# Graph attention in one program: 64 columns of edges looked up on TensorE, the rest gathered straight into the scans' tile

## The chip, the core and the metric

The kernel runs on one core of a Trainium2 chip. A core has TensorE (matmuls into PSUM), VectorE, ScalarE, GpSimd (POOL) and SyncE (SP); they run apart and meet at semaphores. Tiles lie in SBUF, 128 partitions wide; tables lie in HBM and move by DMA, which SyncE, ScalarE and GpSimd issue. Indirect DMAs, which gather or scatter rows by an index for each partition, are issued by GpSimd. The metric is the device time of one execution in microseconds; lower is better.

## What is computed

Four residual blocks follow each other on x (3125 x 256): a quaternion graph convolution, a mixture of four dense experts gated by graph attention, an edge attention, and a sparse mixture of sixteen experts. The change lies in the second block, which the reference computes so (cut):

```python
h = (x_flat @ W_gat).reshape(M, HEADS, NUM_EXPERTS)          # 4 heads x 4 features
a_src = (h * att_src).sum(-1); a_dst = (h * att_dst).sum(-1)
e = leaky_relu(a_src[src] + a_dst[dst], 0.2)                 # 32768 edges and a loop per node
ee = exp(e - segment_max(e, dst)[dst])
alpha = ee / segment_sum(ee, dst)[dst]
agg = segment_sum(h[src] * alpha, dst)                       # -> scores -> top 2 of 4 gates
for ei in range(NUM_EXPERTS):                                # every expert on every row
    hh = gelu(x @ W1[ei] + b1[ei])
    out = out + g[..., None] * (hh @ W2[ei] + b2[ei])
```

Here x has 3125 rows after a layer norm, W1 is 256 x 512 and W2 512 x 256 for each expert, all in f32. The experts' rows don't depend on the attention: only the gates g do, which are applied later.

## The kernel before

The program is written by hand, engine by engine, in phases. A phase is a block in which each engine has its own list of instructions; it ends in a barrier of all engines, and semaphores carry every dependency inside it. Nothing reorders the lists: an engine that waits holds back all that stands behind. The nodes are laid as 25 tiles of 128 rows (NT; node t*128+p stands in partition p of tile t), five groups of five tiles (NG, GT).

The 32768 edges have been sorted by destination in an earlier phase. They stand as 128 partitions x 256 columns (NJ2), a partition holding 256 edges in a row, with src2 and dst2 their ends and keep2 and pen2 marking where a destination's run begins. gnn0_dense, the phase that ends the first block, also makes dst2 and these marks, in a chain on VectorE (sorted_keys) that stands ahead of its first sums.

Then a layer norm phase makes XNT0, the normalised x transposed, and HG, 24 numbers per node: 16 features and room for two times four scores. gat_phase follows, two phases in itself.

The first (L1474 to L1515) multiplies HG by the attention vectors, stores HG to the table h_tab, clears the table adst_tab, and scatters each node's destination score to the place of its first edge (L1512, 25 indirect DMAs on GpSimd).

The second (L1533 to L1681) does two things at once. The edge part: GpSimd copies 16 columns of src2 to iS and gathers h_tab's row for each edge, a column of 128 edges with each DMA (L1547, 256 of them, in two buffers hs of 16). VectorE moves each 16 columns into feat and score (L1566, L1567); after the last it scans the 256 columns for running maxima (L1575), forms the exponents' arguments AE, has ScalarE take the exponent (L1657), multiplies the features by it (L1584) and scans sums into ST (L1586, L1589), which SyncE stores as gat_tab (L1676) for merge_phase. The expert part: 20 steps (STEPS), five row groups for each of four experts. up(n) is 16 matmuls of 128x320 into psH (L1606), gelu(n) four GELUs on ScalarE (L1633), down(n) 20 matmuls of 128x256 into psY (L1617), whose rows ScalarE copies to Ye (L1652) and SyncE stores to ye_tab (L1672). TensorE's order is up(n+1), down(n). The exponent stands in ScalarE's list after step EXP_AT:

```python
EXP_AT = STEPS - 3
...
if n == EXP_AT:
    act.wait_ge(args, 1)
    a.activation(flat, flat, ACT.Exp).then_inc(exps, 1)
```

merge_phase, router_phase, gate_phase and add_experts_phase then use gat_tab and ye_tab. ScalarE also clears a table for the last block (disp_tab) in five pieces beside the first three steps.

Of the kernel before, what the change touches and what calls it, by code (L numbers as in the profile page):

```python
# [22 lines left out]
I32 = mybir.dt.int32  # L23
# [100 lines left out]
def table_rows(tab):  # L124
    return tab.rearrange("(t p) f -> p t f", p=P)


def bass_gnn_moe_kernel(nc, x, src, dst, edge_weight, g0_w1, g0_w2, g0_gamma, g0_beta, f0_wgat,
# [50 lines left out]
    with top:  # L179
# [939 lines left out]
        def sorted_keys(block, sb, ps, sem, first, key_out, keep, pen, cont):  # L1119
# [9 lines left out]
            psG, psS = ps("psG", [P, 512]), ps("psS", [P, 512])  # L1129
            iotas, chain, hots, gridded, totals, summed, stepped, shifted = (  # L1130
# [5 lines left out]
            def on_vector(dve):  # L1136
# [15 lines left out]
                dve.sem_inc(hots, 1)  # L1152
                dve.wait_ge(gridded, 1)
# [11 lines left out]
                run_flags(dve, c, steps, nextf, T, keep, pen, cont, tmp)  # L1165

            def on_tensor(pe):
                pe.wait_ge(hots, 1)
                for h in range(NT):
                    ins = nc.tensor.matmul(psG[:, 0:T], hot_row[:, h, :], hot_col[:, h, :], start=(h == 0), stop=(h == NT - 1))  # L1170
                ins.then_inc(gridded, 1)
                pe.wait_ge(totals, 1)
                nc.tensor.matmul(psS[:, 0:1], upper[:, :], total[:, :], start=True, stop=True).then_inc(summed, 1)
                pe.wait_ge(stepped, 1)
                nc.tensor.matmul(psS[:, 1:2], shift[:, :], steps[:, 0:1], start=True, stop=True).then_inc(shifted, 1)
            return on_vector, on_tensor


        def gnn0_dense(H, gam, bet, first, key_out, keep, pen, cont):
            ctx, sb, ps, sem = phase()  # L1180
            with ctx:
# [15 lines left out]
                with nc.Block() as block:  # L1197
                    keys_on_vector, keys_on_tensor = sorted_keys(block, sb, ps, sem, first, key_out, keep, pen, cont)

                    @block.sync  # L1200
                    def _(sp):
# [5 lines left out]
                        for g in range(2, NG):  # L1207
                            sp.wait_ge(added, g - 1)
                            load(g)

# [249 lines left out]
        EXP_AT = STEPS - 3  # L1460
        ye_tab = [dram(f"ye_tab{e}", [NP, D]) for e in range(E0)]

        def gat_phase(HG, self_score, XNT, b1T, tails):

            H, F, W = 4, 16, 24
            ctx, sb, ps, sem = phase()
            with ctx:
                att = sb("att", [P, 2, F])
                prod = sb("prod", [P, NT, F])
                zeros = sb("zeros", [P, NJ2 * H])  # L1470
                b1r, psB = sb("b1r", [E0 * FC0, P]), ps("psB", [P, 512])
                b1_in, b1_turned, b1_out = sem("b1_in"), sem("b1_turned"), sem("b1_out")
                att_in, chain, cleared, blank, stored, moved = (sem(n) for n in ("att_in", "chain", "cleared", "blank", "stored", "moved"))
                with nc.Block() as block:  # L1474
                    @block.sync
                    def _(sp):
                        for n, dr in enumerate((f0_att_src, f0_att_dst)):
                            sp.dma_start(att[:, n, :], dr.rearrange("h e -> (h e)").partition_broadcast(P)).then_inc(att_in, 16)
                        sp.dma_start(b1r[:, :], f0_b1.rearrange("e (c p) -> (e c) p", p=P)).then_inc(b1_in, 16)
                        sp.wait_ge(cleared, 1)  # L1480
                        sp.dma_start(adst_tab[0:E2, :].rearrange("(p j) w -> p (j w)", j=NJ2), zeros[:, :]).then_inc(blank, 16)
                        sp.wait_ge(chain, 6)
                        sp.dma_start(table_rows(h_tab), HG[:, :, :]).then_inc(stored, 16)
                        sp.wait_ge(stored, 16)

                    @block.vector
                    def _(dve):
                        c = Count(dve, chain)
                        v.memset(zeros[:, :], 0.0).then_inc(cleared, 1)
                        dve.wait_ge(att_in, 32)  # L1490
                        for n in range(2):
                            c.seq(v.tensor_tensor(prod[:, :, :], HG[:, :, 0:F], att[:, n, :].unsqueeze(1).broadcast_to([P, NT, F]), ALU.mult))
                            c.seq(v.tensor_reduce(HG[:, :, F + H * n:F + H * (n + 1)], prod[:, :, :].rearrange("p t (h c) -> p t h c", h=H), AX, ALU.add))
                        c.seq(v.tensor_tensor(self_score[:, :, :], HG[:, :, F:F + H], HG[:, :, F + H:F + 2 * H], ALU.add))
                        c.seq(v.scalar_tensor_tensor(self_score[:, :, :], self_score[:, :, :], 0.2, self_score[:, :, :], ALU.mult, ALU.max))

                    @block.tensor
                    def _(pe):
                        pe.wait_ge(b1_in, 16)
                        nc.tensor.transpose(psB[:, 0:E0 * FC0], b1r[:, :], ident[0:E0 * FC0, 0:E0 * FC0]).then_inc(b1_turned, 1)  # L1500

                    @block.scalar
                    def _(act):
                        act.wait_ge(b1_turned, 1)
                        a.copy(b1T[:, :], psB[:, 0:E0 * FC0]).then_inc(b1_out, 1)

                    @block.gpsimd
                    def _(pool):
                        pool.wait_ge(blank, 16)
                        pool.wait_ge(chain, 4)  # L1510
                        for t in range(NT):
                            pool.indirect_dma_start(out=adst_tab, out_offset=bass.IndirectOffsetOnAxis(ap=first2[:, t:t + 1], axis=0),  # L1512
                                                    in_=HG[:, t, F + H:W], in_offset=None).then_inc(moved, 16)
                        pool.wait_ge(moved, 16 * NT)
            ctx, sb, ps, sem = phase()  # L1515
            with ctx:
                hs, hd, adst = sb("hs", [P, 2, J2, W]), sb("hd", [P, W]), sb("adst", [P, NJ2, H])
                iS = sb("iS", [P, 2, J2], I32)
                feat, score = sb("feat", [P, F, NJ2]), sb("score", [P, H, NJ2])
                M, AE = sb("M", [P, H, NJ2 + 1]), sb("AE", [P, 2, H, NJ2])  # L1520
                ST = sb("ST", [P, NJ2, W])
                blank, blanked, blank_set = sb("blank", [P, J1 * D]), sem("blanked"), sem("blank_set")
                got = [sem("got0"), sem("got1")]
# [4 lines left out]
                psY = ps("psY", [P, 3, 512])  # L1528
                w_in, y_stored = [sem("w_in0"), sem("w_in1")], [sem("y_stored0"), sem("y_stored1")]
                hidden, acted, rows_out, rows_read = (sem(n) for n in ("hidden", "acted", "rows_out", "rows_read"))  # L1530
                staged, spread, args, exps, states, stored, chain = (sem(n) for n in ("staged", "spread", "args", "exps", "states", "stored", "chain"))
                with nc.Block() as block:
                    @block.gpsimd  # L1533
                    def _(pool):

                        pool.indirect_dma_start(out=hd[:, :], out_offset=None, in_=h_tab,
                                                in_offset=bass.IndirectOffsetOnAxis(ap=dst2[:, 0:1], axis=0)).then_inc(first_in, 16)

                        def body(i):
                            for s in range(2):  # L1540
                                if not zero(i):
                                    hold(pool, spread, 2 * i + s - 1)
                                cols = bass.ds((2 * i + s) * J2, J2)
                                nc.gpsimd.tensor_copy(iS[:, s, :], src2[:, cols]).then_inc(staged, 1)
                                hold(pool, staged, 2 * i + s + 1)
                                for j in range(J2):
                                    pool.indirect_dma_start(out=hs[:, s, j, :], out_offset=None, in_=h_tab,  # L1547
                                                            in_offset=bass.IndirectOffsetOnAxis(ap=iS[:, s, j:j + 1], axis=0)).then_inc(got[s], 16)
                        loop(pool, NB2 // 2, body)

                    @block.vector
                    def _(dve):
                        c = Count(dve, chain)
                        v.memset(blank[:, :], 0.0).then_inc(blank_set, 1)
                        dve.wait_ge(first_in, 16)
                        dve.wait_ge(adst_in, 16)
                        c.seq(v.tensor_copy(adst[:, 0, :], hd[:, F + H:W]))
                        for h in range(H):
                            c.inc(v.tensor_tensor_scan(score[:, h, :], keep2[:, :], adst[:, :, h], 0.0, ALU.mult, ALU.add))
                        c.wait()  # L1560

                        def body(i):
# [1119 lines left out]
```

## Time and profile before

| | us |
|---|---|
| median of 3 runs | 3231.88 (3225.32 to 3237.17) |
| the profiled execution | 3227.09 |
| its span | 3225.3 |
| gat_phase in it | 1178 to 1607 |
| busy over the span: TensorE, VectorE, ScalarE, GpSimd | 2237.8, 1824.7, 840.4, 1555.6 |

Times in the trace are counted from the span's start. PE is TensorE, PEld its weight loads, DVE VectorE, ACT ScalarE, POOL GpSimd, SPq what SyncE issues. A matmul in f32 stands as two records, so x32 of them are 16 matmuls; the timeline merges equal instructions that follow each other and gives the first's start. In brackets stands how long the engine was idle before an instruction and what released it; "issue" is idle time in which it waited for nothing that the trace shows. [...]

### The profile page before, as it was taken

The numbers are of one execution on the slowest core, as the hardware profiler recorded it, in microseconds if no ns is written. First come the engines' busy times: TensorE is split into PE (matmuls) and PEld (weight loads), VectorE is DVE, ScalarE is ACT, GpSimd is POOL, SyncE is SP. The second block draws the span as 40 slices with busy tenths as digits, with TensorE's granted clock in tenths as the row PEclk, the third lists the DMA queues.
The fourth block names the chain that finished last, engine by engine and source line by source line (L and its number), as shares of the span: only waits on it lengthen the run. The fifth ranks groups of instructions, "written<-read, shape, count | busy, mean of one in ns | idle before, by whom it ended". The sixth has DMA issues, their size and how long they took to land. (4 is left out here: it accounts for less than half of the span.)

```text
span 3225.3 us, 49870 instructions
## 1 busy us (share of the span) xinstructions
PE 2237.8 (69%) x10607; PEld 1674.2 (52%) x10608; DVE 1824.7 (57%) x4577; ACT 840.4 (26%) x2016; POOL 1555.6 (48%) x1330
## 2 busy tenths in 40 slices
PE   3577777877772647999525777888888756139973
PEld 2455565656551435777422455555555534139961
DVE  3756778687774230000357468888888855324437
ACT  0111222222211312222201155454455511013320
POOL 0387888888871027777220066666566500340023
PEclk8666878787775858999855889999999976569985
DMA  6567777777776004221223365555555514312232
GB/s 227 136 95 115 118 119 131 125 121 128 117 117 172 0 12 171 64 64 42 75 70 129 113 182 165 162 159 159 159 163 163 161 48 175 121 64 70 71 119 93
DMA packets 264225, 378.46 MB, mean 117 GB/s; under 512 B 37179, under 2 KB 196819, under 8 KB 263379
## 3 DMA queue, kind: packets, MB, share of 16 engines
q0 software_dynamic: 110368, 188.67, 29.1%
q1 hardware_dynamic: 133155, 149.25, 15.0%
q10 hardware_dynamic: 20624, 39.59, 3.3%
q8 instruction: 38, 0.62, 0.1%
q14 instruction: 40, 0.33, 0.0%
HBM read 245.92 MB, written 131.48 MB: 117 GB/s over the span
## 5 line engine op out<-in xcount | busy, mean ns | idle before, releaser
L1113 POOL DMA_INDIRECT sum_tab<-Vs,spot x416 | 697.7, 1677 | 174.9 <-issue 96.8
L2209 POOL DMA_INDIRECT KV<-kv_tab,iS x448 | 443.4, 990 | 217.3 <-issue 124.5
L1019 PE MATMUL psV<-XN,Bs 128*128 x832 | 318.1, 493 | 152.5 <-issue 128.7
L1019 PEld LDWEIGHTS psV<-XN,Bs 128*128 128x128 f32 x832 | 156.7, 228 | 285.1 <-issue 278.8
L1547 POOL DMA_INDIRECT hs<-h_tab,iS x256 | 243.5, 951 | 88.6 <-issue 76.6
L2373 PE MATMUL psQ<-Qs,hotT 128*128 x904 | 248.5, 422 | 21.4 <-issue 12.1
L2384 PE MATMUL psO<-msg,hot 128*128 128x264 f32 x896 | 234.3, 406 | 17.4 <-issue 8.7
L1088 ACT COPY Vs<-psV 128x512 f32<-128x512 f32 x208 | 121.9, 586 | 454.9 <-DMA sum_tab<-Vs,spot 350.0
L1606 PE MATMUL psH<-XNT,W1s 128*128 128x320 f32 x640 | 179.7, 439 | 64.2 <-DMA W2s<-in_L_ffn_W_dram 45.9
L2373 PEld LDWEIGHTS psQ<-Qs,hotT 128*128 128x128 f32 x904 | 168.7, 204 | 85.8 <-issue 59.6
L2384 PEld LDWEIGHTS psO<-msg,hot 128*128 128x128 f32 x896 | 166.9, 196 | 61.9 <-issue 26.3
L1566 DVE COPY feat<-hs 128x256 f32 (+1 forms) x16 | 7.8, 488 | 319.3 <-DMA hs<-h_tab,iS 319.3
L1606 PEld LDWEIGHTS psH<-XNT,W1s 128*128 128x128 f32 x640 | 123.5, 194 | 115.1 <-DMA W2s<-in_L_ffn_W_dram 46.1
L1617 PE MATMUL psY<-W2s,hT 128*128 128x256 f32 x800 | 175.8, 379 | 0.0
L2112 POOL DMA_INDIRECT chosen_y<-y_tab,pos x50 | 48.0, 960 | 263.7 <-POOLq L149 248.8
L2238 DVE TENSOR_TENSOR KV<-KV,psQ 128x1024 f32<-128x1024 f32 x112 | 136.8, 1221 | 66.3 <-PE psQ L2373 21.8
L1029 PE MATMUL psR<-fall,same 128*128 128x1 f32 x832 | 139.1, 301 | 47.7 <-DVE same L873 47.7
L1029 PEld LDWEIGHTS psR<-fall,same 128*128 128x128 f32 x832 | 138.9, 264 | 51.4 <-issue 40.9
L1617 PEld LDWEIGHTS psY<-W2s,hT 128*128 128x128 f32 x800 | 152.0, 190 | 22.7
L2436 ACT ACTIVATE away<-iota_free,dlN 128x128 f32<-128x128 f32 x452 | 144.4, 390 | 70.2 <-PE psO L2384 37.0
L1946 POOL DMA_INDIRECT disp_tab<-XNR,pos x50 | 48.7, 974 | 222.4 <-DVEq L1930 207.5
L1038 PE MATMUL psB<-same,hot 128*128 128x128 f32 x832 | 151.1, 344 | 0.0
(525 smaller groups left out, 4258.9 us busy)
## 6 DMA issues: line engine op xcount, KB each, us to landing
kb<-key_rows SPq DMA_DIRECT2D x104, 256.0 KB, 3.9
sum_tab<-zeros ACTq DMA_DIRECT2D x52, 256.0 KB, 3.0
parts<-sum_tab SPq DMA_DIRECT2D x20, 640.0 KB, 6.6
ye_tab<-Ye SPq DMA_DIRECT2D x20, 640.0 KB
Y<-ye_tab SPq DMA_DIRECT2D x20, 640.0 KB, 9.6
disp_tab<-blank ACTq DMA_DIRECT2D x5, 1792.0 KB
lowB<-sort_tab SPq DMA_DIRECT2D x23, 384.0 KB, 6.2
xb<-disp_tab SPq DMA_DIRECT2D x68, 128.0 KB
```

Of the source, the lines that this page charges most:

```text
L1019: ins = nc.tensor.matmul(psV[:, r % 2, x, :], Bs[:, q % 2, 2 * h + x, :], XN[:, bass.ds(t, 1), :].rearrange("p a d -> p (a d)"), start=Tru ...
L1029: ins = nc.tensor.matmul(psR[:, u:u + 1], same[:, s, u, :], fall[:, :], start=True, stop=True)
L1038: ins = nc.tensor.matmul(psB[:, q % 2, x, :], hot[:, s, u, :], same[:, s, u, :], start=True, stop=True)
L1113: pool.indirect_dma_start(out=sum_tabs[k], out_offset=bass.IndirectOffsetOnAxis(ap=spot[:, s, u:u + 1], axis=0), in_=Vs[:, j % VR, :], in_ ...
L1547: pool.indirect_dma_start(out=hs[:, s, j, :], out_offset=None, in_=h_tab, in_offset=bass.IndirectOffsetOnAxis(ap=iS[:, s, j:j + 1], axis=0 ...
L1606: ins = nc.tensor.matmul(psH[f % 2][:, hf, 0:HN], W1s[:, e % 2, k, f * P:(f + 1) * P], XNT[:, g, k, hf * HN:(hf + 1) * HN], start=(k == 0) ...
L1617: ins = nc.tensor.matmul(psY[:, (n * GT + t) % 3, 0:D], hT[:, n % 2, f, t * P:(t + 1) * P], W2s[:, e % 2, f, :], start=(f == 0), stop=(f = ...
L2209: pool.indirect_dma_start(out=KV[:, s, u, :], out_offset=None, in_=kv_tab, in_offset=bass.IndirectOffsetOnAxis(ap=iS[:, s, u:u + 1], axis= ...
L2238: v.tensor_tensor(KV[:, s, u:u + QU, 0:D], KV[:, s, u:u + QU, 0:D], psQ[:, k % 2, :].rearrange("p (x d) -> p x d", d=D), ALU.mult).then_in ...
L2373: ins = nc.tensor.matmul(psQ[:, (k + 1) % 2, x * D:(x + 1) * D], hotT[:, (k + 1) % 2, x * P:(x + 1) * P], Qs[:, bass.ds(t, 1), :].rearrang ...
L2384: ins = nc.tensor.matmul(psO[:, x // 2, 0:AW], hot[:, QU * slot + x, :], msg[:, (k - 1) % 2, x, :, :].rearrange("p h c -> p (h c)"), start ...
L2436: a.activation(away[:, x, :], iota_free[:, :], ACT.Square, bias=dlN[:, bass.ds(QU * n + x, 1)]).then_inc(squared, 1)
```

## The change

gat_phase becomes one phase. Its first DMAs are b1 and the first expert's weights, and TensorE's list begins with b1's transposition and up(0); the scores, the scatter and the gathers go on beside the experts. HG's fields change places (scores first, features in fields 8 to 24).

Of the 256 columns of edges the last 64 (NLU) aren't gathered. For such a column a one-hot of the source's low seven bits (hotL, 128x128) is multiplied on TensorE with all 25 tiles' features (wide, 128x400) into psL; VectorE multiplies by a one-hot of the high bits (hotH) and sums over the tiles into ST (select). A look-up stands after each of the five row groups of down(n), until all 64 are done, which is in the thirteenth step. psY has two PSUM banks instead of three, psL the two that this and b1's own bank leave. The low bits, transposed, are made in sorted_keys and stored to sort_tab by gnn0_dense; eight columns of them at a time are broadcast back to all partitions (lowB).

The other 192 columns are gathered by GpSimd straight into ST, in a list without copies of indices, and the features are scaled and scanned there in place. EXP_AT is one step earlier. disp_tab is cleared in ten pieces beside five steps, out of a tile that is AE's place.

The core of the diff (the rest renames, or moves the same instructions):

```diff
-        EXP_AT = STEPS - 3
+        EXP_AT = STEPS - 4
+        LBN, LSL = 8, 2
+        NLU = 64
+        NG2 = NJ2 - NLU
+        GB, GS = 16, 3
...
+                c.seq(v.tensor_single_scalar(lowi[:, :], src[:, :], P - 1, ALU.bitwise_and))
+                c.seq(v.tensor_copy(lowf[:, :], lowi[:, :]))
...
+                dve.wait_ge(lows_turned, 1)
+                v.tensor_copy(low_rows[:, :], psG[:, 0:T]).then_inc(lows_made, 1)
...
+                        pool.wait_ge(scored, 1)
+                        pool.wait_ge(zeroed, 16)
+                        for t in range(NT):
+                            pool.indirect_dma_start(out=adst_tab, out_offset=bass.IndirectOffsetOnAxis(ap=first2[:, t:t + 1], axis=0),
+                                                    in_=HG[:, t, H:2 * H], in_offset=None).then_inc(moved, 16)
+                        pool.wait_ge(tabled, 16)
...
+                        for b in range(NG2 // GB):
+                            if b >= GS:
+                                pool.wait_ge(got[b % GS], 16 * GB * (b // GS))
+                            for j in range(b * GB, (b + 1) * GB):
+                                pool.indirect_dma_start(out=ST[:, j, :], out_offset=None, in_=h_tab,
+                                                        in_offset=bass.IndirectOffsetOnAxis(ap=src2[:, j:j + 1], axis=0)).then_inc(got[b % GS], 16)
...
+                        def one_hots(k):
+                            dve.wait_ge(lowB_in[k % LSL], 16 * (k // LSL + 1))
...
+                            c.inc(v.tensor_tensor(hotH[:, k % 2, :, :], iota_free[:, 0:NT].unsqueeze(1).broadcast_to([P, LBN, NT]),
+                                                  highf[:, NG2 + k * LBN:NG2 + (k + 1) * LBN].unsqueeze(2).broadcast_to([P, LBN, NT]), ALU.is_equal))
+                            c.inc(v.tensor_scalar(hotL[:, k % 2, :, :], lowB[:, k % LSL, :, :], iota_part[:, 0:1], None, ALU.is_equal))
...
+                        def select(j):
+                            dve.wait_ge(weighed, j + 1)
+                            v.tensor_reduce(ST[:, NG2 + j, A0:W], picked[:, j % 3, :, :].rearrange("p t f -> p f t"), AX, ALU.add).then_inc(selected, 1)
+                        one_hots(0)
+                        dve.wait_ge(att_in, 32)
...
+                        dve.sem_inc(scored, 1)
...
+                        for j in range(NLU):
+                            if j % LBN == 2 and j // LBN + 1 < NLU // LBN:
+                                one_hots(j // LBN + 1)
+                            dve.wait_ge(looked, j + 1)
+                            if j >= 3:
+                                dve.wait_ge(selected, j - 2)
+                            v.tensor_tensor(picked[:, j % 3, :, :], psL[:, j % 2, 0:NL].rearrange("p (t f) -> p t f", f=F),
+                                            hotH[:, j // LBN % 2, j % LBN, :].unsqueeze(2).broadcast_to([P, NT, F]), ALU.mult).then_inc(weighed, 1)
+                            if j:
+                                select(j - 1)
...
+                        def look_up():
+                            j = column[0]
...
+                            if j % LBN == 0:
+                                pe.wait_ge(onehots, j // LBN + 1)
+                            if j >= 2:
+                                pe.wait_ge(weighed, j - 1)
+                            nc.tensor.matmul(psL[:, j % 2, 0:NL], hotL[:, j // LBN % 2, j % LBN, :], wide[:, :, :].rearrange("p t f -> p (t f)"),
+                                             start=True, stop=True).then_inc(looked, 1)
...
+                                if n or t >= 2:
+                                    pe.wait_ge(rows_read, n * GT + t - 1)
...
+                            while k < min(NLU // LBN, LSL + (n + 1) * GT // LBN):
+                                lows(k)
+                                k += 1
+                            if n == 3:
+                                sp.wait_ge(moved, 16 * NT)
+                                sp.dma_start(adst[:, :, :], adst_tab[0:E2, :].rearrange("(p j) w -> p j w", j=NJ2)).then_inc(adst_in, 16)
```

TensorE's list from the start of gat_phase, before (psB takes b1's transposition; x20 are one down projection):

```order
-L1497 UNCONDITIONAL_BRANCH
-L1500 MATMUL psB<-ident,b1r 128x16
-L1474 UNCONDITIONAL_BRANCH
-L1594 UNCONDITIONAL_BRANCH
-L1606 MATMUL psH_10<-XNT,W1s 128x320 x32
-L1617 MATMUL psY<-W2s,hT 128x256 x20
-L1606 MATMUL psH_10<-XNT,W1s 128x320 x16
```

And with the change (psL takes b1, then the look-ups of columns 0, 1, ...):

```order
+L1619 UNCONDITIONAL_BRANCH
+L1664 MATMUL psL<-ident,b1r 128x16
+L1648 MATMUL psH_9<-XNT,W1s 128x320 x32
+L1659 MATMUL psY<-W2s,hT 128x256 x4
+L1634 MATMUL psL<-wide,hotL 128x400
+L1659 MATMUL psY<-W2s,hT 128x256 x4
+L1634 MATMUL psL<-wide,hotL 128x400
```

The branch between b1 and the first up projection, where the phase ended, is gone, and each four matmuls of a down projection are followed by one of 400 columns.

SyncE's list over the same stage, before, up to the first rows of the experts (the branches are the ends and starts of phases):

```order
-L1478 DMA att<-in_L_ffn_att_src_dram 128x16
-L1478 DMA att<-in_L_ffn_att_dst_dram 128x16
-L1479 DMA b1r<-in_L_ffn_b_dram 16x128
-L1481 DMA adst_tab<-zeros 128x1024
-L1483 DMA h_tab<-HG 128x25x24
-L1474 UNCONDITIONAL_BRANCH
-L1660 UNCONDITIONAL_BRANCH
-L1662 DMA adst<-adst_tab 128x1024
-L1665 DMA W1s<-in_L_ffn_W_dram 128x2x512
-L1666 DMA W2s<-in_L_ffn_W_dram 128x4x256
```

And with the change:

```order
+L1717 DMA b1r<-in_L_ffn_b_dram 16x128
+L1709 DMA W1s<-in_L_ffn_W_dram 128x2x512
+L1710 DMA W2s<-in_L_ffn_W_dram 128x4x256
+L1720 DMA att<-in_L_ffn_att_src_dram 128x16
+L1720 DMA att<-in_L_ffn_att_dst_dram 128x16
+L1715 DMA lowB<-sort_tab 128x1024 x2
+L1709 DMA W1s<-in_L_ffn_W_dram 128x2x512
+L1710 DMA W2s<-in_L_ffn_W_dram 128x4x256
+L1725 DMA adst_tab<-AE 128x1024
+L1727 DMA h_tab<-HG 128x25x24
```

The weights stand second and third instead of behind a phase, and the clearing of adst_tab, which the scatter waits for, stands behind both experts' weights and the first low parts.

## Rows read from the trace of the kernel before

**Rows 1.** Windows: length; PE, PEld, DVE, ACT, POOL busy; clock, DMA share, GB/s.

```profile
1178.00:1220.00 42.00, 0.28 (x1) 0.17 (x1) 3.73 (x7) 0.17 (x1) 24.28 (x25) 0.50 0.11 22
1220.00:1227.50 7.50, 0.01 (x1) 0.01 (x1) 4.19 (x4) 0.00 (x0) 5.30 (x7) 0.50 0.87 294
1247.00:1553.00 306.00, 306.00 (x1280) 242.79 (x1278) 10.55 (x30) 89.63 (x160) 224.26 (x248) 1.00 0.27 75
```

**Rows 2.** Timeline, the stage's start: start us, duration us, operation, idle before.

```profile
1178.01 0.35 SPq L1478 DMA_DIRECT2D att<-in_L_ffn_att_src_dram  x1
1184.26 1.01 POOL L1512 DMA_INDIRECT adst_tab<-HG,first  x1 [199.67 <-DVE self_score L1495]
1219.99 0.32 SPq L1662 DMA_DIRECT2D adst<-adst_tab  x1
1220.83 0.46 SPq L1666 DMA_DIRECT2D W2s<-in_L_ffn_W_dram  x1
1227.49 1.97 PE L1606 MATMUL psH<-XNT,W1s 128*128 128x320 f32 x3 [45.94 <-DMA W2s<-in_L_ffn_W_dram]
```

**Rows 3.** The page's groups, the gathers: busy, mean ns, idle before.

```profile
L1547 POOL DMA_INDIRECT hs<-h_tab,iS x256 | 243.5, 951 | 88.6 <-issue 76.6
```

**Rows 4.** Timeline from the last gathers to the stage's end, by engine.

```profile
1549.17 1.28 ACT L1657 ACT_TABLE_LOAD   x1
1567.13 1.91 ACT L1657 ACTIVATE AE<-AE 128x2048 f32<-128x2048 f32 x1 [16.68 <-DVEq L1580]
1548.58 4.47 PE L1606 MATMUL psH<-XNT,W1s 128*128 128x320 f32 x16
1571.21 6.67 PE L1606 MATMUL psH<-XNT,W1s 128*128 128x320 f32 x16 [18.16 <-ACT hT L1633]
1577.71 17.43 PE L1617 MATMUL psY<-W2s,hT 128*128 128x256 f32 x80
1558.83 0.48 DVE L1566 COPY feat<-hs 128x256 f32 x1 [20.10 <-DMA hs<-h_tab,iS]
1586.74 0.18 DVE L1591 COPY tails<-ST 128x24 f32<-128x24 f32 x1
1595.98 0.52 SPq L1676 DMA_DIRECT2D gat_tab<-ST  x1
```

**Rows 5.** Timeline of TensorE, one step and the next's start.

```profile
1307.12 8.78 PE L1606 MATMUL psH<-XNT,W1s 128*128 128x320 f32 x32
1315.74 8.80 PE L1617 MATMUL psY<-W2s,hT 128*128 128x256 f32 x40
1324.37 8.78 PE L1606 MATMUL psH<-XNT,W1s 128*128 128x320 f32 x32
```

**Rows 6.** Timeline, ScalarE in the phase before: copies behind 128x400 matmuls.

```profile
1055.33 0.49 ACT L1287 COPY O1T<-ps 128x400 f32 x1 [0.85 <-PE ps L1263]
1056.67 0.49 ACT L1287 COPY O1T<-ps 128x400 f32 x1 [0.85 <-PE ps L1263]
```

**Rows 7.** Groups by line, VectorE, 1178 to 1670, shapes kept apart.

```profile
L1581 DVE COPY ST<-M 128x1024 f32<-128x1024 f32 x1 | 1.3, 1264 | 0.1
L1492 DVE TENSOR_TENSOR prod<-HG,att 128x400 f32<-128x400 f32 x2 | 1.2, 576 | 1.9 <-DMA att<-in_L_ffn_att_dst_dram 1.8
L1744 DVE TENSOR_REDUCE SC<-agg 128x100 f32<-128x400 f32 x1 | 0.9, 859 | 0.0
```

**Rows 8.** Timeline, the phase before: VectorE's key chain, TensorE's wait on a copy.

```profile
1001.91 0.41 DVE L1155 COPY starts<-psG 128x256 f32<-128x256 f32 x1
1006.09 1.49 DVE L1220 TENSOR_TENSOR nx<-parts 128x1280 f32<-128x1280 f32 x1
1012.01 0.47 PE L1253 MATMUL psT<-ident,nx 128*128 128x128 f32 x1 [0.21 <-ACT NXT L1283]
```

**Rows 9.** Window of the attention stage, and its gathers on the page.

```profile
1860.00:2570.00 710.00, 569.98 (x2495) 404.62 (x2496) 571.73 (x946) 359.59 (x967) 436.39 (x462) 0.95 0.57 163
L2209 POOL DMA_INDIRECT KV<-kv_tab,iS x448 | 443.4, 990 | 217.3 <-issue 124.5
```

More of the change, by code:

```diff
@@ L1469, in gat_phase @@
                 prod = sb("prod", [P, NT, F])
-                zeros = sb("zeros", [P, NJ2 * H])
-                b1r, psB = sb("b1r", [E0 * FC0, P]), ps("psB", [P, 512])
+                b1r = sb("b1r", [E0 * FC0, P])
                 b1_in, b1_turned, b1_out = sem("b1_in"), sem("b1_turned"), sem("b1_out")
[L1473 to L1519, printed above, removed]
+                att_in, nulled, zeroed, scored, tabled, moved = (sem(n) for n in ("att_in", "nulled", "zeroed", "scored", "tabled", "moved"))
+                hd, adst = sb("hd", [P, W]), sb("adst", [P, NJ2, H])
@@ L1527, in gat_phase @@
                 psH = [ps("psH0", [P, 2, 512]), ps("psH1", [P, 2, 512])]
[L1528 removed]
+                psY, psL = ps("psY", [P, 2, 512]), ps("psL", [P, 2, 512])
                 w_in, y_stored = [sem("w_in0"), sem("w_in1")], [sem("y_stored0"), sem("y_stored1")]
                 hidden, acted, rows_out, rows_read = (sem(n) for n in ("hidden", "acted", "rows_out", "rows_read"))
[L1531 removed]
+                args, exps, states, stored, chain = (sem(n) for n in ("args", "exps", "states", "stored", "chain"))
+                pieces_of = disp_tab.rearrange("(p j) f -> p j f", j=DB)
+                pieces = [pieces_of[:, b * JC:(b + 1) * JC, :] for b in range(DB // JC)]
+                assert NL <= 512 and NLU % LBN == 0 and NG2 % GB == 0 and DB % JC == 0 and 2 * H * NJ2 >= JC * D >= NJ2 * H
                 with nc.Block() as block:
@@ L1634, in gelu @@
                                              bias=b1T[:, n // NG * FC0 + f:n // NG * FC0 + f + 1]).then_inc(acted, 1)
-                        runs = disp_tab.rearrange("(p j) f -> p j f", j=DB)
-                        pieces = [runs[:, b * J1:(b + 1) * J1, :] for b in range(DB // J1)]
                         def clear(piece):
-                            rows = piece.shape[1]
-                            act.dma_start(piece, blank[:, 0:rows * D].rearrange("p (j f) -> p j f", f=D)).then_inc(blanked, 16)
-                        act.wait_ge(blank_set, 1)
+                            act.dma_start(piece, blank.rearrange("p (j f) -> p j f", f=D)).then_inc(blanked, 16)
+                        act.wait_ge(b1_turned, 1)
+                        a.copy(b1T[:, :], psL[:, 0, 0:E0 * FC0]).then_inc(b1_out, 1)
+                        act.wait_ge(b1_out, 1)
+                        act.wait_ge(nulled, 1)
                         gelu(0)
```

131 lines of the change are left out of this document (89 added, 42 removed).

## Prediction

> **What bounds the kernel now.** I started from the windows by stage, which give each engine's busy time between two instants; the change lies between 1178 and 1607 us of a span of 3225.3 us [rows 1]. The reader is to see that TensorE has nothing to do from 1178 to 1227.5 (42 us in which GpSimd scatters, 7.5 us in which the experts' weights come at 294 GB/s), and that from 1247 to 1553 it is never idle and has its full clock, 1.00.
>
> The timeline says why. The scatter's 25 DMAs start at 1184.26; only after the last does a new phase begin, whose first DMA goes out at 1219.99, so the first expert matmul starts at 1227.49 [rows 2]. The 256 gathers (0.951 us each, about 0.30 of issue between two [rows 3]) land last at 1558.83. ScalarE loaded the table for its exponent at 1549.17 and had to wait until 1567.13, because the argument needs every gather; the next step's GELU stands behind the exponent on ScalarE, and TensorE waits 18.16 us for that GELU [rows 4]. So two things bound the stage: TensorE's work, which starts late, and the gathers, which stop it once. VectorE's scans are done at 1586.92, but their store is issued at 1595.98, for on SyncE it stands behind the last expert rows, and these are TensorE's, done at 1577.71 + 17.43 = 1595.14 [rows 4]. TensorE's end is the stage's end, then and with the change.
>
> **The change part by part.** *The start.* There is one phase now, and SyncE issues b1 and the first expert's weights as its first three DMAs. Before, W2s was issued third, 0.84 us after the first, and TensorE started 6.66 us later, with 512 KB (adst) ahead of the weights [rows 2]. The stage's first DMA stays at 1178.01, so W2s goes out at 1178.85; with the full 6.66 us TensorE starts at 1185.5, without the 512 KB (1.8 us at 294 GB/s) at 1183.7. I take 1185.0, 42.5 us earlier; the ends are 42.0 and 43.8.
>
> *TensorE's own work.* Before it was 1227.49 to 1595.14, 367.65 us. Of that 18.16 are the stall, and 2.2 are lost after it: the half up projection from 1571.21 takes 6.50 us to the next start, where a whole one takes 8.62 [rows 4, 5]. This leaves 347.3: 20 steps of 17.25 us [rows 5] and 2.3 of a slow first step. Added are 64 look-ups, f32 matmuls of 128x400. This shape stands in the trace: two of them per 1.34 us, by the copies that follow each pair [rows 6], so 0.672 each and 43.0 us. The step between 256 and 320 columns (0.432 and 0.539 us, 20 and 16 matmuls in rows 5) gives 0.673 for 400, so nothing below. Above: if each look-up pays a fresh wait like TensorE's 0.21 us on a copy [rows 8], 56.4 us.
>
> *What the look-ups wait for.* One stands behind four psY matmuls (1.73 us), so they come every 2.40 us, five in a row, and then TensorE has 8.6 us of up projection. Behind a look-up that waits stand all experts' matmuls. Per column VectorE needs a multiply of 400 elements (0.576 us) and a sum over 400 that lie strided (0.576 to 0.859), and per eight columns the one-hots (1264 ns or less for 1024 elements, and some 0.3) [rows 7]: 1.4 us a column and 1.6 once in eight. With two psL banks TensorE doesn't wait until a column costs (5 x 2.40 - 2.40 - 1.6) / 3 = 2.7 us. So nothing, as a rule. One exception: SyncE issues the fourth set of low parts after step 3's last row, and column 18, in that step, needs it. TensorE reaches the look-up that hangs on column 18 8.6 + 1.7 = 10.3 us later; issue, landing (the weights' 6.66), one-hots and a multiply take 9.5. I put 1 us there, 0 to 5, since disp_tab's cleared pieces share the DMA engines. psY with two banks instead of three costs nothing: ScalarE copies one bank out while TensorE fills the other for 1.73 us.
>
> *The gathers.* VectorE's scores now stand behind the first one-hots and the landing of the low parts, and the scatter behind the clearing of adst_tab, the last of 3 MB on the queue: 10.7 us at 294 GB/s and 1.3 of latency (6.66 less 5.3 for 1.5 MB), so it starts at 1191, not 1184.26. Then 25 x 1.28 = 32 us, dst's first row, and 192 x 1.25 = 240: 1464, landed by 1467. The 64th column is looked up in the thirteenth step, which ends at 1185.0 + 19.4 (two up projections and the slow start) + 12.0 + 12 x 20.6 = 1463.6. From 1558.83 VectorE took 8.3 us to the arguments [rows 4]; with the added sum 9, so they are ready at 1476.
>
> *The exponent* stands after the 17th step now, at 1463.6 + 4 x 17.25 = 1532.6: the arguments have waited 56 us, and the stall of 18.16 goes with its 2.2. Late next are ScalarE's own two table loads (1.28 each) and the exponent (1.91): the GELU's first quarter (0.8) comes 0.59 + 4.5 + 0.8 = 5.9 us after the up projection begins, which has 4.3 us of cover; 1.6 us of stall stay. From the exponent's end to the last scan took 1569.04 to 1586.92, 17.9 us [rows 4]; now 1536 to 1554, 23 us ahead of TensorE's end, so strided features may cost twice that.
>
> *The phase before* gets two conversions and two transposes, beside waits, and one copy of 256 columns like that of 0.41 us at 1001.91, in a chain behind which the first sum of parts starts at once [rows 8]: 0.5 us, between 0 (if the parts then land late) and 0.9. The low parts' store stands ahead of nothing.
>
> *The sum.* TensorE ends at 1185.0 + 347.3 + 43.0 + 1.0 + 1.6 = 1577.9, 17.2 us earlier; what follows is as before. Less 0.5 the gain is 16.7 us: 3210.4 on the profiled execution, whose own time is 3227.09 (span 3225.3). The median of the runs shown lies 4.8 above that (3225.32 to 3237.17), and I take the 16.7 from the median: 3215. At the terms' ends the gain is 20 and -2.
>
> [...] VectorE is busy 3 % of the time beside the gathers now, some 40 % with the change. The nearest rows are the attention stage's: VectorE busy 572 of 710 us, and a gather takes 990 ns on the mean [rows 9] against 951 [rows 3], 0.04 x 217 = 9 us, which the 56 us of slack hide. [...]
>
> **The rivals.** *Slower: VectorE holds GpSimd up.* Its place is the 217 indirect DMAs beside the look-ups; at most it can take VectorE's busy time there, 64 x 1.5 + 8 x 1.6 = 109 us. For it: those 0.04 us. Against it: they are only 0.04 under far more of VectorE's work. It costs nothing up to 56 us (0.26 each); from 73 on the kernel is slower than before. At 109 the arguments come 52 us after ScalarE wants them: 3267. *Look-ups that don't fit.* TensorE pays 0.21 us at each (13.4 us), or a column takes VectorE some 3.5 us; no row shows the strided sum itself. The gain is then about 3 us, 3229. Against it: the dearest sum of 400 takes 859 ns. *The gathers were not the bound.* Then the 20.4 us of stall stay, and the kernel is 4 us slower, 3236; ScalarE's wait of 16.68 ahead of the exponent speaks against it.
>
> **How the numbers follow.** A measurement of this kernel tells about 0.3 %, 9.7 us, from no change. The forecast has 0.77, look-ups that don't fit 0.16, the lock 0.05, the last 0.02. Of the forecast's own spread a little lies under 9.7 us, of the second case's a little above. The range goes from the terms' best end and some of the runs' own 5 us, 3206, to a gain of 2 in the second case, 3230. Faster 0.76, same 0.18, slower 0.06.
>
> **What would show it.** The first expert matmul 7 us after the phase's first DMA; by the stores of ye_tab 13 steps of 20.6 us, then 17.25; TensorE busy throughout at 1.00; the gathers landed near the thirteenth step's end; ScalarE's wait ahead of the exponent gone; the last rows 17 us earlier. Waits of TensorE on VectorE's multiply, gathers well over 0.99 us, or a first matmul after 1190 would make the prediction wrong.

## The result, and the profile after

The changed kernel takes 3285.21 us (median of 8 runs, 3280.80 to 3295.65) against 3234.52 us of the kernel before beside it (8 runs, 3225.32 to 3240.97): a ratio of 1.0164, with a 95 % interval of 1.0145 to 1.0184. It is slower, where the prediction said 3215 and faster. Its profiled execution has a span of 3293.9 us.

The stage that the change rewrites gained what was predicted to within a microsecond. In the timeline of the changed kernel's trace (columns: start, duration, engine, line, operation, then the idle time before it and what ended it) it starts like this:

```profile
1188.34 0.35 SPq L1717 DMA_DIRECT2D b1r<-in_L_ffn_b_dram  x1
1189.22 0.46 SPq L1710 DMA_DIRECT2D W2s<-in_L_ffn_W_dram  x1
1194.20 18.01 PE L1648 MATMUL psH<-XNT,W1s 128*128 128x320 f32 x55 [3.92 <-DMA W2s<-in_L_ffn_W_dram]
1203.03 1.01 POOL L1529 DMA_INDIRECT adst_tab<-HG,first  x1 [208.44 <-DMA adst_tab<-AE]
...
1257.40 0.83 PE L1634 MATMUL psL<-wide,hotL 128*128 128x400 f32 x2
1258.08 1.89 PE L1659 MATMUL psY<-W2s,hT 128*128 128x256 f32 x8
...
1267.59 20.96 SPq L1732 DMA_DIRECT2D ye_tab<-Ye  x2
```

The first expert matmul comes 5.86 us after the stage's first DMA, a look-up keeps TensorE for 0.68 us (1257.40 to 1258.08), and the pairs of expert rows go out 41.2 us apart (this one at 1267.59, the one before at 1226.38), which is 20.6 us a step. The same view at the stage's end:

```profile
1544.40 1.28 ACT L1703 ACT_TABLE_LOAD   x1
1545.70 1.91 ACT L1703 ACTIVATE AE<-AE 128x2048 f32<-128x2048 f32 x1
1547.64 2.72 DVE L1610 TENSOR_TENSOR ST<-ST,AE 128x1024 f32<-128x1024 f32 x1 [55.38 <-ACT AE L1703]
1549.77 4.58 PE L1648 MATMUL psH<-XNT,W1s 128*128 128x320 f32 x16 [1.48 <-ACT hT L1679]
...
1571.42 17.43 PE L1659 MATMUL psY<-W2s,hT 128*128 128x256 f32 x80
1572.11 0.18 DVE L1616 COPY tails<-ST 128x24 f32<-128x24 f32 x1
1589.69 0.52 SPq L1743 DMA_DIRECT2D gat_tab<-ST  x1
1601.30 0.24 SPq L1348 DMA_DIRECT2D gat_tab<-zrow  x1
```

ScalarE's exponent follows its table load at once, where it waited 16.68 us before, and TensorE's 18.16 us of stall [rows 4] are 1.48. TensorE ends at 1588.85, 400.5 us after the stage's first DMA; before it was 1595.14 less 1178.01, 417.1. From first DMA to the next phase's first store (gat_tab<-zrow, 1607.5 in the trace of before) it is 413.0 us against 429.5. So 16.5 us are gained there, and the loss has to lie elsewhere.

It lies in the edge attention, which starts some 240 us after this stage and whose code the change does not touch. The tile view of KV gives the gathers that feed it, first and last start at the row's end; the first fence is of the kernel before, the second of the changed one:

```profile
L2209 POOL DMA_INDIRECT KV<-kv_tab,iS x448: 941/949/2022, 1850.2 to 2577.1; - x150
```

```profile
L2276 POOL DMA_INDIRECT KV<-kv_tab,iS x448: 940/946/2030, 1843.7 to 2640.5; - x150
```

The changed kernel reaches this stage 6.5 us earlier and takes 796.8 us from the first gather to the last, not 726.9: 70 us more. A gather itself is no longer (median 949 ns, then 946), so the gathers are not what is slow. The view of the waits names VectorE (total, times, longest), before and after, from 1843 to 2690 us:

```profile
DVE KV L2238 <- issue: 20.3, 51, 0.9
```

```profile
DVE KV L2305 <- issue: 89.0, 68, 6.0
```

"issue" is time in which VectorE waited for nothing that the profile shows: no semaphore, no DMA of data. The total rose by 68.7 us, and the longest from 0.9 to 6.0. The timeline of the changed kernel's VectorE shows two such waits, behind a common one of 0.69 us, all ahead of the multiply of L2305:

```profile
2181.50 1.22 DVE L2305 TENSOR_TENSOR KV<-KV,psQ 128x1024 f32<-128x1024 f32 x1 [0.69 <-issue]
...
2191.44 1.22 DVE L2305 TENSOR_TENSOR KV<-KV,psQ 128x1024 f32<-128x1024 f32 x1 [5.22 <-issue]
...
2250.88 1.22 DVE L2305 TENSOR_TENSOR KV<-KV,psQ 128x1024 f32<-128x1024 f32 x1 [5.78 <-issue]
```

There are twelve of the long ones, 57 to 59 us apart, 4.96 to 6.04 us each and 64.6 us together: one for each jump back of VectorE's loop over the edges. By the trace's records the next instruction of VectorE's sequencer behind the loop's branch starts 2.88 to 3.83 us after it, where before it took 0.31 to 0.36. What is under way in those gaps stands among the DMA queues. First the page's rows for the instruction queue q14 (packets, MB, share of the DMA engines), before and after; then two short windows of the changed kernel, 2186 to 2188 and 2188 to 2190 us, inside the wait that ends at 2191.44:

```profile
q14 instruction: 40, 0.33, 0.0%
```

```profile
q14 instruction: 102, 0.84, 0.1%
```

```profile
q14 instruction: 1, 0.01, 2.7%
q14 instruction: 1, 0.01, 1.0%
```

The reader is to see that the queue has 62 packets more, some 8.2 KB each (0.84 MB by 102), and that two of them come while VectorE stands. Of the five packets from this jump to the next the third comes by 2200 us, and the last two by 2225 and 2245, while VectorE works on. That they are VectorE's instructions is shown below, where instructions added to VectorE's list alone bring these packets and take them away. Within the attention the count is 7 before and 67 after: 60 more, five for each of the twelve jumps. The loop is 286 instructions long in VectorE's list. Its first one is number 1745 of that list before and 1953 after, because the change puts 208 more ahead of it, most of them the multiplies, sums and waits of the 64 columns; its code and length are the same. The theory was therefore that of *place* (a place is an instruction's number in VectorE's list): where the loop lies against the blocks in which instructions are brought decides whether it stays on the chip from pass to pass. The rivals are causes that come with the change's own work: what the stage leaves behind in memory or in the queues, or TensorE's granted clock (a share of its full speed), which is 0.89 over 1845 to 2570 us and was 0.94.

### The profile page after: what moved, and what is told of

Same layout as the page of the kernel before. It is cut to its first block and busy times, and to the rows that moved or that the text cites. A ratio compares the mean times of both kernels' runs of the same rounds, so it can differ in the third digit from the quotient of the medians.

```text
span 3293.9 us, 50105 instructions
## 1 busy us (share of the span) xinstructions
PE 2309.2 (70%) x10737; PEld 1722.2 (52%) x10738; DVE 1916.8 (58%) x4697; ACT 839.2 (25%) x2016; POOL 1503.8 (46%) x1250
## 5 line engine op out<-in xcount | busy, mean ns | idle before, releaser
L1113 POOL DMA_INDIRECT sum_tab<-Vs,spot x416 | 707.2, 1700 | 175.3 <-issue 100.5
L2276 POOL DMA_INDIRECT KV<-kv_tab,iS x448 | 445.7, 995 | 278.7 <-DVE msg L2376 131.2
L2440 PE MATMUL psQ<-Qs,hotT 128*128 x904 | 263.7, 442 | 20.3 <-issue 12.1
L2451 PE MATMUL psO<-msg,hot 128*128 128x264 f32 x896 | 245.3, 421 | 14.2 <-DVE msg L2376 7.8
L2440 PEld LDWEIGHTS psQ<-Qs,hotT 128*128 128x128 f32 x904 | 182.0, 217 | 87.4 <-issue 57.2
L1538 POOL DMA_INDIRECT ST<-h_tab,src x192 | 183.4, 955 | 58.5 <-issue 58.5
L2305 DVE TENSOR_TENSOR KV<-KV,psQ 128x1024 f32<-128x1024 f32 x112 | 136.8, 1221 | 123.7 <-issue 89.0
L2451 PEld LDWEIGHTS psO<-msg,hot 128*128 128x128 f32 x896 | 174.0, 205 | 60.8 <-issue 21.3
L1659 PE MATMUL psY<-W2s,hT 128*128 128x256 f32 x800 | 184.3, 379 | 0.0
L2311 DVE TENSOR_REDUCE S<-KV 128x32 f32<-128x1024 f32 x112 | 135.9, 1214 | 11.6
```

Source lines behind the costliest of these rows:

```text
L1113: pool.indirect_dma_start(out=sum_tabs[k], out_offset=bass.IndirectOffsetOnAxis(ap=spot[:, s, u:u + 1], axis=0), in_=Vs[:, j % VR, :], in_ ...
L1538: pool.indirect_dma_start(out=ST[:, j, :], out_offset=None, in_=h_tab, in_offset=bass.IndirectOffsetOnAxis(ap=src2[:, j:j + 1], axis=0)).t ...
L1659: ins = nc.tensor.matmul(psY[:, (n * GT + t) % 2, 0:D], hT[:, n % 2, f, t * P:(t + 1) * P], W2s[:, e % 2, f, :], start=(f == 0), stop=(f = ...
L2276: pool.indirect_dma_start(out=KV[:, s, u, :], out_offset=None, in_=kv_tab, in_offset=bass.IndirectOffsetOnAxis(ap=iS[:, s, u:u + 1], axis= ...
L2305: v.tensor_tensor(KV[:, s, u:u + QU, 0:D], KV[:, s, u:u + QU, 0:D], psQ[:, k % 2, :].rearrange("p (x d) -> p x d", d=D), ALU.mult).then_in ...
L2440: ins = nc.tensor.matmul(psQ[:, (k + 1) % 2, x * D:(x + 1) * D], hotT[:, (k + 1) % 2, x * P:(x + 1) * P], Qs[:, bass.ds(t, 1), :].rearrang ...
```

## Experiments

A filler is a one-element memset on VectorE into a tile that nobody reads; 48 of them took 0.7 us, beside waits. It moves the loop by one place.

**Undo the place alone, and do the place alone.** 48 fillers in the changed kernel put the loop on 2001, which is 256 beyond the place of before. In the kernel before, 209 fillers put it on 1953, the place of after.

```diff
+                PAD = 48
+                fill = sb("fill", [P, PAD])
...
                         for j in range(NLU):
+                            if j == 12:
+                                for n in range(PAD):
+                                    v.memset(fill[:, n:n + 1], 0.0)
```

> The changed kernel with 48 one-element memsets added to VectorE's list beside the look-ups, where VectorE is idle; nothing else differs. In the trace of the changed kernel the graph attention's stage is 16.3 us shorter, as forecast, but the edge attention after it, whose code is the same, is 70 us longer, and there VectorE shows one wait of 5 to 6 us in each pass of its loop that nothing releases, while one instruction queue moves 67 packets instead of 7. Theory A, the place: counted in VectorE's list the loop of 286 instructions began at place 1745 before and at 1953 with the change, and from there each pass has to fetch its instructions again. The 48 memsets put it at 2001, 256 further on than before, which is the old place in blocks of any power of two up to 256. Then the 70 us go: about 3217 us, some 7 packets in that stage, no waits of 5 us. Rival B, data: the tables or tiles that the edge attention reads lie otherwise, or gathers were slowed. The list's place is then nothing to it, and the time stays at 3285 us.

> The kernel before with 209 one-element memsets in VectorE's list of the expert stage, behind the first scans, where VectorE waits some 20 us for the first gathers; this puts the edge attention's loop at place 1953, where it is in the changed kernel. Theory A: the edge attention becomes 70 us longer, about 3304 us, with 5 to 6 us of wait in each pass and some 67 packets. Rival B: no longer than before, 3235 us, give or take what the memsets cost where they delay the first buffer (0 to 3 us).

Measured: with 48 fillers the changed kernel takes 3220.46 us, a ratio to before of 0.9964 (0.9946 to 0.9982). The kernel before with 209 fillers takes 3296.97 us, 1.0205 (1.0171 to 1.0240). The tile view of the attention's gathers and the view of VectorE's waits (1843 to 2690 us) of the changed kernel with 48 fillers:

```profile
L2281 POOL DMA_INDIRECT KV<-kv_tab,iS x448: 941/947/2027, 1844.1 to 2564.9; - x150
```

```profile
DVE KV L2310 <- issue: 23.7, 58, 0.8
```

The same two views of the kernel before with 209:

```profile
L2213 POOL DMA_INDIRECT KV<-kv_tab,iS x448: 940/946/1990, 1862.8 to 2655.3; - x150
```

```profile
DVE KV L2242 <- issue: 83.9, 58, 6.1
```

Both halves of the theory hold: 48 instructions that do nothing take the 70 us away (720.8 us, 42 packets), and 209 that do nothing bring 65.6 us to a kernel without the change (792.5 us, 102 packets, again twelve waits of 4.67 to 6.08). The first expert stage of the changed kernel is the same with fillers (413.0 us from 1188.6 to 1601.6), so nothing of the change had to go, and what it leaves behind in memory or in the queues is not the cause.

**How often the costly places repeat.** 128 fillers (place 2081) and 16 (1969).

> As the first, with 128 memsets: the loop begins at 2081, which is the changed kernel's place 1953 in blocks of 128 instructions and half a block off in blocks of 256. Both readings belong to theory A. If what is fetched at a time is 128 instructions or fewer, the edge attention stays slow (about 797 us from its first to its last gather); if it is 256, this place is a fast one (about 727 us). Rival B: 797 us, as without.

> As the first, with 16 memsets: the loop begins at 1969. Theory A: slow places form a narrow band, and this tells on which side of 1953 it goes on; by the packets of some 8 KB per pass and a loop of 18.3 KB I hold slow (797 us) and fast (727 us) equally likely, and nothing between the two. Rival B: 797 us.

Measured: 3286.58 us with 128 fillers (attention 796.1 us, 103 packets) and 3235.52 us with 16 (734.5 us, 42 packets). A shift of 128 changes nothing, one of 16 or 48 takes the loss away. So the cost repeats with 128 instructions or with a part of them; the table below excludes 64 (remainder 17 is costly and 81 free) and 32 (33 is costly and 1 free). By the places alone another period above 120 could do the same; the packets speak for 128. In the trace of the changed kernel VectorE gets through 121 to 132 instructions, its sequencer's included, between the third and fourth and between the fourth and fifth packet of a pass: 126.4 on the mean of the 24 such stretches, for 8192 bytes each. So I put 128 instructions to a packet, an estimate, and 64 bytes to an instruction (8192 by 128), which makes the loop 18.3 KB. The other value, blocks of 256, fails by the places: the loop is 256 and 30 more, so it would touch one block more at 29 of 256 places, and 1953 and 2081, which lie 128 apart, could not both be among these. Both are costly, with 796.8 and 796.1 us.

**Where the costly band ends.** Five more places, all in the changed kernel, now with the fillers behind the last look-up:

```diff
                         select(NLU - 1)
+                        for n in range(PAD):
+                            v.memset(fill[:, n:n + 1], 0.0)
```

> The changed kernel with 96 memsets behind the last look-up: the attention loop on place 2049, which is 1 beyond a multiple of 128. Theory A, in the form that instructions come in blocks of 128 and only loops of 286 that touch one block too many are slow (about 30 of 128 places, between those just above 4 and those just under 49): fast, attention about 721 to 735 us, instruction packets about 42, time 3216 to 3236. Rival (the place has to be far from 33 in any direction, or some other thing of the fill decides): slow, 790 us, 3285.

> The changed kernel with 120 memsets behind the last look-up: the attention loop on place 2073, which is 25 beyond a multiple of 128. Theory A in the block form: slow like place 33, attention about 795 us, about 102 instruction packets, about 5.5 us of instruction wait in each of 13 passes, time about 3285. Rival (only places from 33 up are slow): fast, about 3220.

> The changed kernel with 8 memsets behind the last look-up: attention loop on place 1961, 41 beyond a multiple of 128. Known so far: slow at 25 and 33, fast at 1, 49 and 81. Theory A with three blocks of 128 being enough and a loop of 286 instructions (2 x 128 + 30): the slow places are a band of about 29, its upper end between 33 and 48, its lower end between 4 and 20; 41 may be either, but if 41 is slow (about 3285), 9 must be fast, and if 9 is slow, 41 must be fast (about 3225). Rival (the slow band is wider, so another block or window than 3 x 128 decides): both 9 and 41 slow.

> The changed kernel with 104 memsets behind the last look-up: attention loop on place 2057, 9 beyond a multiple of 128. Theory A with a band of about 29 slow places: the opposite of what place 41 gives, or fast with it if the band's upper end lies between 38 and 40; slow means about 3285 and 102 packets, fast about 3225 and 42. Rival (a wider band): slow together with 41.

> The changed kernel with 112 memsets behind the last look-up: attention loop on place 2065, 17 beyond a multiple of 128. Theory A with a band of about 29 slow places: slow (about 3285, 102 packets) unless the band's upper end lies above 45. Rival (a narrower band, under 17 places, around 25 and 33): fast, about 3225.

Every version with all 64 columns looked up or none, by its loop's place, with the remainder by 128, the packets of the instruction queue in the whole run, first to last gather of the attention, and the time (medians where there are several):

| version | place | remainder | packets | gathers, us | time, us |
|---|---|---|---|---|---|
| after, 96 fillers | 2049 | 1 | 42 | 729.4 | 3225.07 |
| after, 104 | 2057 | 9 | 42 | 727.2 | 3224.88 |
| after, 112 | 2065 | 17 | 104 | 790.3 | 3280.66 |
| after, 120 | 2073 | 25 | 103 | 789.3 | 3294.47 |
| after | 1953 | 33 | 102 | 796.8 | 3285.21 |
| before, 209 | 1953 | 33 | 102 | 792.5 | 3296.97 |
| after, 128 | 2081 | 33 | 103 | 796.1 | 3286.58 |
| after, 8 | 1961 | 41 | 42 | 733.8 | 3235.58 |
| after, 16 | 1969 | 49 | 42 | 734.5 | 3235.52 |
| before | 1745 | 81 | 40 | 726.9 | 3234.52 |
| after, 48 | 2001 | 81 | 42 | 720.8 | 3220.46 |

There are two groups and nothing between them: 40 to 42 packets and 721 to 735 us, or 102 to 104 packets and 789 to 797 us. (The versions with fewer columns, below, lie on free places too: 42 to 44 packets and 723 to 737 us.) The costly remainders are 17, 25 and 33, the free ones 1, 9, 41, 49 and 81. The block theory asks for a band of 29: 286 is two blocks of 128 and 30 more, so for 29 of 128 places the loop touches four blocks and for the other 99 three. With the costly band starting at 10, 11 or 12 every place of the table comes out right; a band wider than 31 or narrower than 17 is excluded. The reading that fits is that three blocks stay on the chip through a pass and four do not. In the trace of before no packet of the queue comes from 1944.4 to 2588.2 us, through twelve jumps back; in that of the changed kernel each pass brings five, with a wait of some 5.4 us at the jump. That the packets come because blocks had to go is my estimate from these counts and places, as no trace shows what is kept. Four blocks would make four fetches; that the fifth is the block behind the loop, brought ahead, would fit, but no run shows it.

**What the look-ups cost, with the loop on a free place.** 48 and 32 columns are looked up instead of 64, with the fillers that put the loop on 2001 again; then 32 without any filler, where the shorter list leaves it on 1841, remainder 49.

```diff
-        EXP_AT = STEPS - 4
+        EXP_AT = STEPS - 3
...
-        NLU = 64
+        NLU = 32
```

(With 48 columns EXP_AT stays at STEPS - 4.)

> 48 columns looked up instead of 64 (208 gathered instead of 192), the exponent still after the 17th step, and 104 one-element memsets behind VectorE's last look-up, which put its edge-attention loop on place 2001, the place of the version with 48 memsets. Theory A (the loop's place decides the edge attention; in the dense stage TensorE's work is the bound, and the gathers still have slack): TensorE loses 16 look-ups of 0.67 us = 10.7 us; the gathers end 16 x 1.25 = 20 us later, the arguments about 1511, against 1533.6 when ScalarE asks for them, so no new stall; the attention stays near 721 us; all in all 10.7 us better than the version with 48 memsets and 64 columns: about 3210, ratio to before 0.993. Rival (the gathers, not TensorE, have become the bound of the stage): no better or up to 9 us worse than that version, 3220 to 3229.

> 32 columns looked up, 224 gathered, the exponent after the 18th step, and 160 memsets behind the last look-up (attention loop on place 2001). Theory A: TensorE loses 32 look-ups, 21.5 us, and ends about 1567.5; the gathers land near 1518, the arguments are ready near 1531, the exponent is asked for near 1540, so TensorE has no stall but the 1.5 us of the exponent's tables; VectorE's scans end near 1568, level with TensorE. About 21 us better than the version with 48 memsets and 64 columns: 3199, ratio to before 0.990. Rival (scans over strided tiles, 24.6 us, or the gathers become the bound): the scans end after TensorE, or ScalarE waits for the arguments; the gain shrinks to the 10 us of 48 columns or less, 3208 to 3215.

> 32 columns looked up, the exponent after the 18th step, and no memsets: the shorter list puts the edge-attention loop on place 1841, which is 49 beyond a multiple of 128, like the version with 16 memsets. Theory A (blocks of 128 instructions): fast, about 44 instruction packets, attention 721 to 735 us, time like the 32-column version with 160 memsets, 3198 (3192 to 3212), ratio to before about 0.989 to 0.993. Rival (that version was fast for another reason than the loop's place, for instance through the 160 memsets themselves): over 3260.

Measured: 48 columns 3213.53 us, ratio 0.9938 (0.9915 to 0.9961); 32 columns with fillers 3198.40 us, 0.9890 (0.9858 to 0.9922); 32 without fillers 3207.74 us beside 3242.00 of before, 0.9903 (0.9873 to 0.9932). From the stage's first DMA to the next phase's first store it is 402.6 us with 48 (1189.2 to 1591.8), 391.7 with 32 and fillers (1182.5 to 1574.2) and 391.1 without (1183.5 to 1574.6): 10.4 and 21.3 us under the 413.0 of 64 columns, where 10.7 and 21.5 were expected. The stage shortens by what TensorE no longer does. In the timeline of the version with 32 and fillers:

```profile
1534.51 1.28 ACT L1707 ACT_TABLE_LOAD   x1
1535.81 1.91 ACT L1707 ACTIVATE AE<-AE 128x2048 f32<-128x2048 f32 x1
1537.75 2.72 DVE L1614 TENSOR_TENSOR ST<-ST,AE 128x1024 f32<-128x1024 f32 x1 [12.64 <-ACT AE L1707]
...
1561.76 0.37 ACT L1702 COPY Ye<-psY 128x256 f32<-128x256 f32 x1 [1.35 <-PE psY L1663]
1562.23 0.18 DVE L1620 COPY tails<-ST 128x24 f32<-128x24 f32 x1
```

Both waits are nearly used up: VectorE has the arguments 12.6 us before it gets the exponent, and its scans end within half a microsecond of the last expert rows. Still fewer columns should make the scans or the gathers the end; that was not run. With 32 columns the kernel beats both others, the one before by about 1 %, and it needs no filler, as its loop's place happens to be free.

## Why the prediction was wrong

*The step that failed* is the last of the sum, "what follows is as before". The sum counted instructions by their time, one by one, and only in the stage that they stand in. It never asked what 208 more of them do to the place of VectorE's later loop. No rival had it either: two of them made the kernel slower, VectorE holding GpSimd up (to 3267; "the lock" among the chances) and gathers that were not the bound (3236), and both were put into the changed stage. The error is 70 us by the trace, four times the gain that the prediction was about.

*TensorE's start*: 7.0 us after the first DMA by the prediction, 5.86 measured, inside the ends that it gave. Most of the 512 KB that stood ahead of the weights is seen in it: W2s to first matmul took 4.98 us, not 6.66 [rows 2].

*The look-ups*: 0.672 us each were taken from pairs of copies behind the same shape [rows 6], 0.68 is measured; steps of 20.6 us as said; no fresh wait at each. TensorE waited once for VectorE's multiply, 1.5 us, where 1.0 for the late low parts was put.

*The phase before*: from the last scatter into sum_tab to the stage's first DMA it is 203.0 us before (975.0 to 1178.01) and 203.3 with the change (985.0 to 1188.34); 0.5 more was said.

*The gathers*: the scatter started 14.7 us after the first DMA (13 said), and VectorE waited 55.4 us for the exponent (56 us of slack said). The mean of one gather is this row of the page, to be read beside the 951 ns of [rows 3] and the 990 of [rows 9]:

```profile
L1538 POOL DMA_INDIRECT ST<-h_tab,src x192 | 183.4, 955 | 58.5 <-issue 58.5
L2276 POOL DMA_INDIRECT KV<-kv_tab,iS x448 | 445.7, 995 | 278.7 <-DVE msg L2376 131.2
```

So a gather is 4 ns longer than before, 0.8 us in all, where the prediction's estimate was 9. The mean hides where: of the 192 gathers only six took over 0.97 us, and five of these (1.02 to 1.19 us, where 0.95 is usual) ran beside a wide one-hot of 0.74 to 0.84 us. The timeline shows one of these pairs:

```profile
1256.92 0.84 DVE L1556 TENSOR_SCALAR hotL<-lowB,iota_part 128x1024 f32<-128x1024 f16 x1
1257.56 1.02 POOL L1538 DMA_INDIRECT ST<-h_tab,src  x1 [0.30 <-issue]
```

Beside the eight wide one-hots nine gathers ran, and the other four of these took 0.95 us like the rest. A slow one lost 0.07 to 0.24 us and not a one-hot's whole length, together 0.7 us. Why these five were slow no run shows. The second row shows who waits in the attention now: GpSimd idles 131.2 us for VectorE's msg (68.2 before). A reader who looks for the cause there meets the follower; the row of VectorE's "issue" waits is one step nearer.

*The exponent and the scans*: 1.48 us of stall (1.6 said). The strided multiplies take 2.72 us, and the scans 24.6 us after the exponent (1547.64 to 1572.29) instead of 17.9; both lie under TensorE's work, as said.

*The sum for the stage* was 17.2 us for TensorE's end; 16.6 are measured (417.1 less 400.5). The changed kernel on a free place gains 12.0 us on the median (3232.42 of before beside 3220.46; by the interval 6 to 17), and the prediction said 16.7.

*What stays open.* A few microseconds move from execution to execution: the last scatter into sum_tab, in the first block, starts at 975.0 us in the trace of before, 985.0 in that of after, 984.6 with 48 fillers and 989.5 in the kernel before with 209, so this isn't the change's. The attentions on free places spread over 721 to 737 us, and which wait makes that was not tried. TensorE's granted clock over 1845 to 2570 us is 0.96 with 48 fillers and 0.90 in the kernel before with 209: it follows the place, as VectorE's waits do. A share of its own was not measured; the twelve waits alone are 64.6 of the 70 us. With 112 and 120 fillers the twelve waits are shorter, 56.5 and 49.4 us together, and the attention is nearly as long (790.3 and 789.3 us). So the price of a jump back is not one number, and what the rest of the loss is there stays open. That the instructions lie in blocks of 128 is worked out from packet size and places; no trace shows an address.

## What to carry to other kernels

A program's loops are not independent of what is added ahead of them on the same engine: 208 more of them moved this loop to a place where each pass brought five packets of instructions again and VectorE stood 4.96 to 6.04 us at its jump back (64.6 us in twelve waits, of 70 that the stage lost), so whoever adds instructions looks at the place of every later loop of that engine, and at the packets of the instruction queues in the profile. This loop is costly at few places (29 of 128 by the block theory, 17 to 31 by the runs alone if the period is 128); filling instructions or a different count of unrolled work moved it off them. And before a good change is thrown away for a bad total, the time is to be compared stage by stage, those that the diff does not touch first.

## What the runs showed of the hardware

VectorE's instructions came in packets of 8.2 KB, one for 121 to 132 instructions in the changed kernel's edge attention. Its loop of 286 ran without a packet from pass to pass at five of the eight remainders tried (40 to 44 packets in the run) and with five packets a pass at the other three (102 to 104). The waits that came with them had no releaser: they stand as "issue" (4.96 to 6.04 us in the changed kernel, where 0.9 was the longest before), and only the instruction queue's packets, 102 instead of 40, tell what they are. Of nine gathers beside a wide one-hot of VectorE five took 1.02 to 1.19 us instead of 0.95. The multiply by the exponents, 1024 fp32 elements a partition, took 2.72 to 2.75 us over the scans' tile, where an element of a feature lies 24 elements from the next, and 1.25 in the contiguous tile of before.
